# Two AdaLN blocks on one core: six weight tiles of the second feed-forward placed in other attention groups, the first group's weight loads ahead of its probabilities, and selected tiles behind additions

## The chip, the cores and the metric

The kernel runs on one NeuronCore of a Trainium2 chip. The metric is the device time of one execution in microseconds; of the kernel before it is the median of three executions.

## What is computed

Two transformer blocks with adaptive layer norm, over x of shape (4, 512, 512), float32. Block 0 attends over 32 query "heads" of width 16 inside each token and has a clustered feed-forward; the change touches only its last tiles. Block 1 is a grouped-query causal attention and a gated feed-forward whose weights are integers:

```python
q = (hidden_states @ w_q).reshape(B, S, Hkv, g, D)      # 32 query heads, 8 kv heads, D = 128
k = (hidden_states @ w_k).reshape(B, S, Hkv, D)
v = (hidden_states @ w_v).reshape(B, S, Hkv, D)
scores = jnp.einsum('bqhgd,bkhd->bhgqk', q, k) * scale
scores = jnp.where(causal, scores, -jnp.inf)
probs = jax.nn.softmax(scores.astype(jnp.float32), axis=-1)
attn = jnp.einsum('bhgqk,bkhd->bqhgd', probs, v)
attn = attn.reshape(B, S, Hq * D) @ w_o
...
w = wq.astype(jnp.float32) * scale[:, None]             # gate, up and down alike
h = jax.nn.silu(gate) * up
```

## The kernel before, in words

Each float32 factor of a product is split into a rounded high part and the remainder (low part); a product is two or three matmuls of such parts. GpSimd splits the attention's weights, ScalarE writes high parts, VectorE low parts.

**Groups and units.** Block 1's attention goes over 16 groups: two pairs of batch rows, 8 key/value heads each (`NKV = 8`). A group has 8 units (2 batch rows by 4 query heads, `UNITS`). `over_groups` (L1399) writes every engine's program: groups 0, 1, 2 as such; 3 to 6 as a loop that also turns chunks of the second pair's input (`turns`); 7 (`LAST_0`) and 8 (`NKV`) as such; 9 to 14 as a loop; 15 as such. The loop 9 to 14 and group 15 carry weight tiles (`keeps`).

**A unit u on TensorE** (`body`, L1953): `scores(u)`, the query projection of unit u + 2 (L1846), an output projection `out_project` (L1912), which in units 0 to 4 is of the group before and in 6 and 7 of this one, in unit 5 the key projection of the next group, and the value product `outputs(u - 2)` (L1894). **VectorE** (L2405): `maxima(u)` (L2355), `o_low(u - 3)` (L2385), `inverses(u)`, `p_low(u - 2)` (L2379), the transposes of the probabilities within 32x32 blocks (L2371), `q_low(u + 2)`, and `add_out` (L2390), which adds the output projection to the accumulator `acc`. **ScalarE** (L2177): `o_high(u - 3)`, `exps(u)` (L2132), `scale_rows(u)`, `q_high(u + 2)`, `p_high(u - 1)` (L2151).

**SyncE's queue** (`body`, L1557) issues every transfer in program order, and each waits for its semaphore there. Per unit: `turned_blocks<-tp` (L1568) takes the blocks out to memory, 640 KB, and once they have landed four loads `pd<-turned_blocks` (L1581) bring them back in their turned places; `p_high` reads `pd`. Per group: the next group's `wk_in` and `wv_in` (`load_next`, L1488, L1490) behind unit 0, `wq_next` (`load_next_q`, L1494) behind unit 1, `wo_in` (`load_out`, L1501) behind unit 2, and the group's values out and back (L1506, L1517). The landing place of the first batch row's values is head 0 of `wo_in`, that of the second is `wk_in`.

**Weight tiles.** The feed-forward's 42 tiles of 128x512 integers (14 chunks of gate, up, down) are turned ahead of time, into `turned_weights` in memory. One tile is a load to `xr` on SyncE (L1540, L1543), the conversion on ScalarE behind `q_high` and ahead of `p_high` (L2200), a transpose on VectorE to `hf_chunk` (`turn_tile`, L2484), and four stores of 64 KB (L1549), which SyncE issues behind the unit's `pd`. `TILE_UNITS` (L1447) puts six into each of groups 9 to 15, in units 1, 2, 3, 5, 6 and 7. The load is issued one unit ahead.

**Around group 8** the first pair's accumulator is gated by GpSimd and stored (`store_out`, L1555), one or two tiles a unit; GpSimd then clears it (L1736), and VectorE waits for `cleared` in unit 6 before its first `add_out` of the group. **In groups 0 to 2** VectorE also finishes eight rows tiles of block 0 (`later_tile`, L774 to L777, at the units of `tile_of`, L754), and in unit 6 of group 2 the variances of these (`variances_2`, L784), in unit 7 a reciprocal (L2426). **Group 15** has, from unit 5 on, the loads of the feed-forward's first inputs (`xt<-x_mid`, L1564, `at_first<-attended`, L1572, 1 MB each) and of turned weights (`load_turned`, L1469) in the same queue.

## Time and profile before

| what | value |
|---|---|
| median of three executions | 1893.97 us (1892.65 to 1898.76) |
| the profiled execution's own time | 1899.11 us |
| its span | 1897.3 us |
| TensorE busy with matmuls | 1822.9 us, 96% |
| VectorE, ScalarE, GpSimd busy | 67%, 59%, 24% |
| mean granted TensorE clock | 0.983 of full speed |
| all DMA | 326.81 MB, mean 172 GB/s |

The profile is one execution; its span goes from the first to the last instruction. An engine's busy share is of the span. Groups 0 to 15 lie between about 207 and 1560 us, 83 to 86 us each; before them is block 0, behind them the feed-forward. "Idle before" in a timeline row is how long the engine had nothing running ahead of that row, and the name behind the arrow is what ended it.

### The profile page before, as it was taken

The numbers are of one execution on the slowest core, as the hardware profiler recorded it, in microseconds if no ns is written. First come the engines' busy times: TensorE is split into PE (matmuls) and PEld (weight loads), VectorE is DVE, ScalarE is ACT, GpSimd is POOL, SyncE is SP. The second block draws the span as 40 slices with busy tenths as digits, with TensorE's granted clock in tenths as the row PEclk, the third lists the DMA queues.
The fourth block names the chain that finished last, engine by engine and source line by source line (L and its number), as shares of the span: only waits on it lengthen the run. The fifth ranks groups of instructions, "written<-read, shape, count | busy, mean of one in ns | idle before, by whom it ended". The sixth has DMA issues, their size and how long they took to land.

```text
span 1897.3 us, 29913 instructions
## 1 busy us (share of the span) xinstructions
PE 1822.9 (96%) x8895; PEld 1520.0 (80%) x8895; DVE 1278.7 (67%) x3024; ACT 1115.7 (59%) x2593; POOL 463.0 (24%) x458
## 2 busy tenths in 40 slices
PE   6898889999999999999999999999999979999999
PEld 4465678888888888888888888888888867888887
DVE  5488667877677676767677777777777766544533
ACT  5464665657566666656666666767676654433331
POOL 3113341222524142323413131230313032010000
PEclk9799999999999999999999999999999989999999
DMA  9203466675655656576767767676776686413010
GB/s 351 78 23 116 130 185 210 181 225 158 214 170 177 200 168 209 159 236 190 222 187 204 217 201 205 199 220 197 215 210 200 180 237 221 137 56 103 30 45 23
DMA packets 229380, 326.81 MB, mean 172 GB/s; under 512 B 25256, under 2 KB 156584, under 8 KB 228912
## 3 DMA queue, kind: packets, MB, share of 16 engines
q1 hardware_dynamic: 228768, 324.73, 56.6%
q8 instruction: 42, 0.69, 0.1%
q10 hardware_dynamic: 528, 1.05, 0.1%
q14 instruction: 42, 0.34, 0.1%
HBM read 198.29 MB, written 127.40 MB: 172 GB/s over the span
## 4 chain that ended last, share of the span: by engine, by line
PE 87%; DVE 4%; ACT 3%; DMA 2%; issue 2%; POOL 1%; SPq 1%; DVEq 0%; ACTq 0%; POOLq 0%
PE ps L1846 25%; PE ps L1912 17%; PE ps L2031 11%; PE ps L1894 10%; PE ps L1879 9%; PE ps L2013 5%; PE ps L1131 1%; DMA turned_blocks<-tp 1%; PE ps L1898 1%; PE ps L1876 1%; PE ps L120 1%; ACT probs L2132 1%; PE ps L1068 1%; PE ps L1099 1%; DVE stats L780 1%
## 5 line engine op out<-in xcount | busy, mean ns | idle before, releaser
L1846 PE MATMUL ps<-hA,wq 128*128 128x512 f32 x1536 | 385.8, 400 | 2.2 <-DVE qT L2330 2.2
L1912 PE MATMUL ps<-wo,oT 128*128 128x512 f32 x1536 | 369.5, 391 | 5.5 <-issue 3.2
L2355 DVE CUSTOM_DVE_ANT_0 ps<-ps,mask 128x512 f32<-128x512 f32 (+3 forms) x512 | 236.0, 523 | 162.0 <-PE ps L1879 161.7
L1912 PEld LDWEIGHTS ps<-wo,oT 128*128 128x128 f32 x1536 | 288.3, 188 | 68.9 <-issue 7.0
L2151 ACT ACTIVATE pt<-pd 128x1280 fp32r<-128x1280 f32 x128 | 163.0, 1274 | 280.6 <-PE ps L1894 255.7
L1846 PEld LDWEIGHTS ps<-hA,wq 128*128 128x128 f32 x1536 | 279.1, 188 | 58.6 <-issue 2.5
L2132 ACT ACTIVATE probs<-ps,nmax 128x512 f32<-128x512 f32 (+3 forms) x512 | 262.7, 531 | 89.5 <-DVE nmax L2355 89.2
L1894 PE MATMUL ps<-pt,V 128*128 128x512 f32 (+2 forms) x1152 | 255.4, 351 | 18.5 <-DVE pt L2379 18.5
L2140 ACT ACTIVATE probs<-probs,rinv 128x512 f32<-128x512 f32 (+3 forms) x512 | 246.3, 552 | 41.8 <-DVE rinv L2361 41.8
L1894 PEld LDWEIGHTS ps<-pt,V 128*128 128x128 f32 x1152 | 198.3, 192 | 47.5 <-issue 22.3
L1879 PE MATMUL ps<-kT,qT 128*128 128x512 f32 (+2 forms) x1152 | 225.2, 340 | 0.0
L1879 PEld LDWEIGHTS ps<-kT,qT 128*128 128x128 f32 x1152 | 198.8, 189 | 20.2
L2371 DVE STREAM_TRANSPOSE tp<-probs 128x384 f32<-128x384 f32 (+2 forms) x512 | 208.0, 444 | 4.6 <-DMA turned_blocks<-tp 2.9
L2379 DVE TENSOR_TENSOR pt<-pd,pt 128x1280 fp32r<-128x1280 f32 x128 | 194.1, 1516 | 1.5 <-ACT pt L2151 1.5
L2031 PE MATMUL ps<-fT,gw 128*128 128x512 f32 x448 | 110.9, 390 | 1.2 <-DVE dgb L2517 1.2
L2031 PE MATMUL ps<-fT,uw 128*128 128x512 f32 x448 | 110.6, 389 | 0.0
L2132 ACT ACTIVATION_READ_ACCUMULATOR probs<-ps,nmax 128x1 f32 x512 | 107.2, 209 | 0.0
L2390 DVE TENSOR_TENSOR acc<-acc,ps 128x512 f32<-128x512 f32 x128 | 85.3, 667 | 29.0 <-PE ps L1912 26.3
L1717 POOL CAST wo<-wo_in 128x512 fp32r<-128x512 f32 x64 | 56.8, 888 | 176.9 <-PE ps L1912 175.9
L1710 POOL CAST wk<-wk_in 128x512 fp32r<-128x512 f32 x15 | 9.7, 644 | 368.2 <-PE ps L1846 350.9
L2031 PEld LDWEIGHTS ps<-fT,gw 128*128 128x128 f32 x448 | 83.9, 188 | 18.8 <-DVE dgb L2517 1.4
L2031 PEld LDWEIGHTS ps<-fT,uw 128*128 128x128 f32 x448 | 84.1, 188 | 17.4
(241 smaller groups left out, 2614.9 us busy)
## 6 DMA issues: line engine op xcount, KB each, us to landing
turned_blocks<-tp SPq DMA_DIRECT2D x128, 640.0 KB, 3.3
pd<-turned_blocks SPq DMA_DIRECT2D x512, 160.0 KB, 3.3
wq_next<-in_L_attn_w_q_dram SPq DMA_DIRECT2D x16, 1024.0 KB, 6.9
wo_in<-in_L_attn_w_o_dram SPq DMA_DIRECT2D x16, 1024.0 KB, 7.3
wm<-in_L_wmod_dram SPq DMA_DIRECT2D x6, 2048.0 KB, 14.3
turned_weights<-hf_chunk SPq DMA_DIRECT2D x168, 64.0 KB, 2.5
turned_values<-tv SPq DMA_DIRECT2D x32, 256.0 KB, 3.4
xh_m<-turned_weights SPq DMA_DIRECT2D x28, 256.0 KB, 3.4
```

The source lines that it names most:

```text
L1846: last = nc.tensor.matmul(ps[:, bank, :], w[i][:, c, cols], hT[k][:, c, b * S:(b + 1) * S], start=(c == 0 and n == 0), stop=(c == DC - 1 a ...
L1879: last = nc.tensor.matmul(dst, qT[x_][:, u % 2, (i - 1) * P:i * P], kT[y_][:, b, 0:KEYS[i]], start=(k == 0), stop=(k == 2))
L1894: last = nc.tensor.matmul(by_quadrant(ps[:, BANK_O, kt * P:]), V[x_][:, b, kt, :], blocks(pt[y_][:, :, first:end]), start=(n == 0 and k == ...
L1912: last = nc.tensor.matmul(ps[:, bank, :], oT[x_][:, b, h, r * P:(r + 1) * P], wo[y_][:, h, :], start=(h == 0 and n == 0), stop=(h == GQ - ...
L2013: last = nc.tensor.matmul(ps[:, t, :], hd[j][k][:, t * P:(t + 1) * P], ww[j][2][:], start=(j == 0 and k == 0), stop=(j == FC - 1 and k == 1))
L2031: last = nc.tensor.matmul(ps[:, 2 * (j % 2) + k, :], ww[j][k][:, c, :], fT[x_][:, c, :], start=(c == 0 and x_ == 0), stop=(c == DC - 1 and ...
L2132: nc.scalar.activation(pe_[:, PO[i]:PO[i] + KEYS[i]], ps[:, BANK_S + bank, col:col + KEYS[i]], ACT.Exp, bias=nmax[:, u % 2, i:i + 1], scal ...
L2140: nc.scalar.activation(v, v, ACT.Identity, scale=rinv[:, u % 2, i:i + 1]).then_inc(scaled, 1)
L2151: nc.scalar.activation(flat(pt[0][:]), flat(pd[:, u % 2]), ACT.Copy).then_inc(phi_done, 1)
L2355: nc.vector.tensor_tensor_reduce(out=v, in0=v, in1=mask[:, TB * P - KEYS[i]:], scale=-1.0, scalar=3e38, op0=ALU.add, op1=ALU.min, accum_ou ...
L2371: last = nc.vector.transpose(out=to[:, t:t + 3 * whole - 2:3], in_=p[:, 0:whole])
L2379: nc.vector.tensor_tensor(flat(pt[1][:]), flat(pd[:, u % 2]), flat(pt[0][:]).bitcast(F32), ALU.subtract).then_inc(plo_done, 1)
```

## The change

1. **Tiles.** Groups 9 to 14 keep six each (`INNER`). The six others go to units 3 and 5 of group 7, 6 and 7 of group 8, and 1 and 2 of group 15 (`TILE_UNITS`); so two of the last group's six stay there and four go earlier. Ahead of group 7's, SyncE waits for `later_stored`.
2. **Group 0's loads.** `load_next`, `load_next_q` and heads 1 to 3 of `wo_in` are issued ahead of unit 0; head 0 follows at unit 2, where all of `wo_in` was loaded. GpSimd waits for both parts.
3. **VectorE's order.** In units 0 to 3 `add_out` goes ahead of `later_tile`. Group 2's variances go from unit 6, ahead of `inverses`, to the end of unit 5; the reciprocal goes to the end of unit 7.

```diff
-                    body(NG - 1, False, True)
+                    body(NG - 1, False)
...
-                TILE_UNITS = {False: (), True: (1, 2, 3, 5, 6, 7)}
+                INNER = range(NKV + 1, NG - 1)
+                TILE_UNITS = {LAST_0: (3, 5), NKV: (6, 7), NG - 1: (1, 2)}
+                INNER_UNITS = (1, 2, 3, 5, 6, 7)
...
+                def units_of(g, keeps):
+                    return INNER_UNITS if keeps else TILE_UNITS.get(g, ()) if isinstance(g, int) else ()
...
+                def step_of(g, i):
+                    q = {LAST_0: 0, NKV: 2, NG - 1: 4}[g] + i
+                    return FC - 2 + q // 3, q % 3
...
-                        def load_out(g):
+                        def load_out(g, heads):
                             reached(sp, wo_split, GQ * g)
-                            sp.sem_inc(waits_seen, 1)
-                            sp.wait_ge(vt_ready, PAIR * g + 1)
-                            sp.dma_start(wo_in[:], wo_v[bass.ds(g % NKV, 1)].rearrange("g p h n -> p (g h) n")) \
+                            sp.dma_start(wo_in[:, heads], wo_v[bass.ds(g % NKV, 1), :, heads].rearrange("g p h n -> p (g h) n")) \
                                 .then_inc(wo_ld, 16)
...
+                            if at_group(g, 0):
+                                load_next(g)
+                                load_next_q(g)
+                                sp.wait_ge(mid_stored, 16 * PAIR * TB)
+                                sp.wait_ge(xh_2, 3)
+                                load_out(g, slice(1, GQ))
...
-                                if at_group(g, 0) and u == 0:
-                                    sp.wait_ge(mid_stored, 16 * PAIR * TB)
-                                    sp.wait_ge(xh_2, 3)
...
+                                    if at_group(g, LAST_0):
+                                        sp.wait_ge(later_stored, 32 * PAIR * DC)
+                                    load_tile(g, units_of(g, keeps).index(u + 1))
...
-                                if u == 0 and more:
+                                if u == 0 and more and not at_group(g, 0):
                                     load_next(g)
-                                if u == 1 and more:
+                                if u == 1 and more and not at_group(g, 0):
                                     load_next_q(g)
...
                                 if u == 2:
-                                    load_out(g)
+                                    sp.sem_inc(waits_seen, 1)
+                                    sp.wait_ge(vt_ready, PAIR * g + 1)
+                                    load_out(g, slice(0, 1) if at_group(g, 0) else slice(0, GQ))
...
-                                    pool.wait_ge(wo_ld, 16 * g + 16)
+                                    pool.wait_ge(wo_ld, 16 * g + 32)
...
-                                if at_group(g, FIRST_T - 1) and u == 6:
-                                    dve.wait_ge(x2_done, NT)
-                                    variances_2(dve, range(PAIR * TB, NT), var_2)
-                                if at_group(g, FIRST_T - 1) and u == 7:
-                                    dve.wait_ge(std_late, 1)
-                                    nc.vector.reciprocal(rstd_2[:, TB * PAIR:], rstd_2[:, TB * PAIR:]).then_inc(std_late, 1)
                                 inverses(g, u)
...
+                                if u < 4 and not first:
+                                    add_out(g - 1, u + 2)
                                 if first and u == 2:
                                     hit_gates(dve)
                                 if tile_of(g, u) is not None:
                                     later_tile(dve, tile_of(g, u))
-                                if u < 4 and not first:
-                                    add_out(g - 1, u + 2)
+                                if at_group(g, FIRST_T - 1) and u == 5:
+                                    dve.wait_ge(x2_done, NT)
+                                    variances_2(dve, range(PAIR * TB, NT), var_2)
```

SyncE's queue, group 0, units 0 to 2, before; `wk_in`, `wv_in`, `wq_next` and `wo_in` from the inputs are the weights of the next group and the output weights:

```order
L1506 DMA turned_values<-tv 128x512
L1568 DMA turned_blocks<-tp 128x1280
L1581 DMA pd<-turned_blocks 32x4x320 x4
L1517 DMA wo_in<-turned_values 32x4x128 x4
L1488 DMA wk_in<-in_L_attn_w_k_dram 128x4x128
L1490 DMA wv_in<-in_L_attn_w_v_dram 128x4x128
L1568 DMA turned_blocks<-tp 128x1280
L1581 DMA pd<-turned_blocks 32x4x320 x4
L1494 DMA wq_next<-in_L_attn_w_q_dram 128x4x512
L1568 DMA turned_blocks<-tp 128x1280
L1581 DMA pd<-turned_blocks 32x4x320 x4
L1501 DMA wo_in<-in_L_attn_w_o_dram 128x4x512
```

The same stretch now:

```order
L1505 DMA wk_in<-in_L_attn_w_k_dram 128x4x128
L1507 DMA wv_in<-in_L_attn_w_v_dram 128x4x128
L1511 DMA wq_next<-in_L_attn_w_q_dram 128x4x512
L1515 DMA wo_in<-in_L_attn_w_o_dram 128x3x512
L1520 DMA turned_values<-tv 128x512
L1594 DMA turned_blocks<-tp 128x1280
L1607 DMA pd<-turned_blocks 32x4x320 x4
L1531 DMA wo_in<-turned_values 32x4x128 x4
L1594 DMA turned_blocks<-tp 128x1280
L1607 DMA pd<-turned_blocks 32x4x320 x4
L1594 DMA turned_blocks<-tp 128x1280
L1607 DMA pd<-turned_blocks 32x4x320 x4
```

Four loads stand ahead of the first turned blocks, and only head 0 of `wo_in` comes behind the last row shown.

SyncE's queue in group 15 from unit 5 on, before (`xr` and `hf_chunk` are the tile's two buffers, `xh_m` takes turned weights back):

```order
L1564 DMA xt<-x_mid 128x4x512
L1568 DMA turned_blocks<-tp 128x1280
L1572 DMA at_first<-attended 128x4x512
L1581 DMA pd<-turned_blocks 32x4x320 x4
L1549 DMA turned_weights<-hf_chunk 32x4x128 x4
L1543 DMA xr<-in_L_ffn_down_wq_dram 128x4x128
L1568 DMA turned_blocks<-tp 128x1280
L1469 DMA xh_m<-turned_weights 128x512 x2
L1581 DMA pd<-turned_blocks 32x4x320 x4
L1549 DMA turned_weights<-hf_chunk 32x4x128 x4
L1543 DMA xr<-in_L_ffn_down_wq_dram 128x4x128
L1568 DMA turned_blocks<-tp 128x1280
```

And now:

```order
L1590 DMA xt<-x_mid 128x4x512
L1594 DMA turned_blocks<-tp 128x1280
L1598 DMA at_first<-attended 128x4x512
L1607 DMA pd<-turned_blocks 32x4x320 x4
L1594 DMA turned_blocks<-tp 128x1280
L1486 DMA xh_m<-turned_weights 128x512 x2
L1607 DMA pd<-turned_blocks 32x4x320 x4
L1594 DMA turned_blocks<-tp 128x1280
```

The stores and the loads of the tiles are gone from between the blocks.

VectorE, group 2, from unit 5's tile to the inverses of unit 6, now; before, the rows L784 and L787 stood directly ahead of the last one:

```order
L776 TENSOR_TENSOR xr<-xr,hf_chunk 128x512
L777 BN_STATS stats<-xr 128x6
L784 BN_AGGR mv_4<-stats 128x2 x8
L787 TENSOR_SCALAR mv_4<-mv_4 128x8
L2383 ISA ps,nmax<-ps,mask 128x512
...
L2374 TENSOR_TENSOR V_289<-wk_in,V_288 128x384
L2413 TENSOR_TENSOR oT_286<-ps,oT_285 128x512
L2353 TENSOR_TENSOR kT_276<-ps,kT_275 128x512
L2389 RECIPROCAL rinv<-rsum 128x4
```

The averages of the statistics now run ahead of the unit's maxima and of `o_low`.

## Rows read from the trace of the kernel before

**Rows 1.** Table of waits, TensorE: who waited for whom, total us, times, longest.

```profile
PE ps L1894 <- DVE pt L2379: 18.5, 9, 6.3
```

**Rows 2.** Timeline of TensorE, groups 0 and 1: start, length, instruction, idle before.

```profile
249.75 1.46 PE L1894 MATMUL ps<-pt,V 128*128 128x512 f32 x6 [1.89 <-DVE pt L2379]
...
262.05 1.60 PE L1894 MATMUL ps<-pt,V 128*128 128x512 f32 x6 [2.39 <-DVE pt L2379]
...
267.20 3.01 PE L1846 MATMUL ps<-hA,wq 128*128 128x512 f32 x12
...
338.96 1.38 PE L1894 MATMUL ps<-pt,V 128*128 128x512 f32 x6
...
348.06 1.38 PE L1894 MATMUL ps<-pt,V 128*128 128x512 f32 x6
...
351.58 3.02 PE L1846 MATMUL ps<-hA,wq 128*128 128x512 f32 x12
```

**Rows 3.** Timeline of TensorE, group 15, unit 7.

```profile
1552.52 2.58 PE L1894 MATMUL ps<-pt,V 128*128 128x512 f32 x6 [6.34 <-DVE pt L2379]
```

**Rows 4.** Windows: stretch, its length, busy us by engine, clock, DMA share, GB/s.

```profile
1094.00:1177.00 83.00, 83.00 (x415) 71.34 (x414) 60.22 (x154) 55.04 (x141) 20.62 (x19) 1.00 0.69 198
264.00:265.00 1.00, 1.00 (x6) 0.90 (x5) 0.01 (x1) 0.18 (x1) 0.00 (x0) 0.50 0.59 246
200.00:210.00 10.00, 9.93 (x55) 8.56 (x56) 2.82 (x8) 7.52 (x11) 5.16 (x4) 1.00 0.00 0
```

**Rows 5.** Chain that ended last, in order of time: start, us, what.

```profile
215.04 2.92 DMA turned_blocks<-tp
...
230.98 7.92 DMA turned_blocks<-tp
...
242.09 9.51 DMA turned_blocks<-tp
...
1530.83 6.92 DMA turned_blocks<-tp
```

**Rows 6.** DMA issues of the whole program: count, KB each, median us to landing.

```profile
turned_blocks<-tp SPq DMA_DIRECT2D x128, 640.0 KB, 3.3
pd<-turned_blocks SPq DMA_DIRECT2D x512, 160.0 KB, 3.3
wq_next<-in_L_attn_w_q_dram SPq DMA_DIRECT2D x16, 1024.0 KB, 6.9
```

**Rows 7.** Timeline of SyncE's queue, group 0: start and length of the issue.

```profile
229.09 0.43 SPq L1494 DMA_DIRECT2D wq_next<-in_L_attn_w_q_dram  x1
```

**Rows 8.** Timelines of VectorE and ScalarE, group 0, unit 4.

```profile
244.16 0.70 DVE L2355 CUSTOM_DVE_ANT_0 ps<-ps,mask 128x512 f32<-128x512 f32 x1
...
244.22 1.28 ACT L2151 ACTIVATE pt<-pd 128x1280 fp32r<-128x1280 f32 x1 [4.74 <-DMA pd<-turned_blocks]
...
245.88 0.68 ACT L2132 ACTIVATE probs<-ps,nmax 128x512 f32<-128x512 f32 x1
```

**Rows 9.** Timeline of ScalarE, group 15, units 6 and 7.

```profile
1545.88 0.63 ACT L2200 ACTIVATE xr<-xr 128x512 f32<-128x512 int32 x1 [7.88 <-DMA xr<-in_L_ffn_down_wq_dram]
...
1548.64 0.69 ACT L2132 ACTIVATE probs<-ps,nmax 128x512 f32<-128x512 f32 x1 [0.49 <-DVE nmax L2355]
```

**Rows 10.** Timeline of GpSimd ahead of group 0.

```profile
196.61 1.29 POOL L475 TENSOR_TENSOR wq<-wq_next,wq 128x512 fp32r<-128x512 f32 x1
```

**Rows 11.** Timeline of SyncE's queue, group 15, unit 5.

```profile
1537.77 3.01 SPq L1581 DMA_DIRECT2D pd<-turned_blocks  x4
```

**Rows 12.** Timelines of GpSimd and TensorE, group 8.

```profile
953.85 3.79 POOL L1736 MEMSET acc<- 128x512 f32 x8 [7.56 <-DMA attended<-acc]
...
963.00 1.47 PE L1894 MATMUL ps<-pt,V 128*128 128x512 f32 x6 [0.49 <-DVE pt L2379]
```

**Rows 13.** Timeline of TensorE, group 1, unit 2.

```profile
312.49 3.02 PE L1912 MATMUL ps<-wo,oT 128*128 128x512 f32 x12 [0.47 <-DVE oT L2385]
```

**Rows 14.** Timeline of VectorE, group 2, unit 6.

```profile
440.29 0.63 DVE L784 BATCH_NORM_AGGREGATE mv<-stats 128x2 f32<-128x6 f32 x8
```

More of the change, by code:

```diff
@@ L1443, in adaln_two_blocks @@
                 AHEAD = 2
-                TILE_UNITS = {False: (), True: (1, 2, 3, 5, 6, 7)}
+                INNER = range(NKV + 1, NG - 1)
+                TILE_UNITS = {LAST_0: (3, 5), NKV: (6, 7), NG - 1: (1, 2)}
+                INNER_UNITS = (1, 2, 3, 5, 6, 7)
                 TILES = 3 * FC
-                assert 2 * (NG - (NKV + 1)) == FC
+                assert 2 * len(INNER) == FC - 2 and 2 * len(TILE_UNITS) == 3 * 2
                 turned_w = nc.dram_tensor("turned_weights", [FC, P, 3, D], F32, kind="Internal").ap()
+                w1 = [w.rearrange("(j p) i -> j p i", p=P) for w in (gate_wq, up_wq)]
+                d1 = down_wq.rearrange("(o p) (j i) -> j p o i", p=P, i=P)
+                t1 = turned_w.rearrange("j (b r) k (a x) -> j k a r b x", r=QD, a=NQD)
                 w2 = [w.rearrange("(m e p) i -> e m p i", e=2, p=P) for w in (gate_wq, up_wq)]
@@ L2449, in body @@
                                     add_out(g, u - 6)
+                                if at_group(g, FIRST_T - 1) and u == 7:
+                                    dve.wait_ge(std_late, 1)
+                                    nc.vector.reciprocal(rstd_2[:, TB * PAIR:], rstd_2[:, TB * PAIR:]).then_inc(std_late, 1)
                         def statistics(r, tile, t):
```

42 lines of the change are left out of this document (24 added, 18 removed).

## The prediction

> **What bounds the kernel now.** I read the table of waits first: TensorE is busy 96% of the span, and what it waits for longest, 18.5 us in nine times, is the low half of the turned probabilities (`p_low`) ahead of the value product [rows 1]. So the question is where those nine lie. TensorE's timeline puts nearly all of them at the two ends of the attention: in group 0 value products wait 1.89 and 2.39 us [rows 2], in group 15 one waits 6.34 us [rows 3]. In the steady groups between them it is busy all the time (83.00 of 83 us, six tiles of other work among it [rows 4]). What the stalls cost beyond the wait is seen in the same timeline: from the value product at 262.05 to the next query projection go 5.15 us (267.20), from that at 348.06 only 3.52 us (351.58) [rows 2]. The work is the same; from 264 to 265 us the granted clock is 0.50, which is 1.2 GHz [rows 4], and 1.6 us are the price.
>
> *Group 0, how the wait comes about.* The turned blocks go to memory and come back. In the chain of waits the way out takes 7.92 us at 230.98 and 9.51 us at 242.09 [rows 5], against a median of 3.3 us over the program [rows 6]. Directly ahead of these two stand, in SyncE's queue, the next `wq`, issued at 229.09 [rows 7], and `wo`, 1 MB each, and such a load takes 6.9 us [rows 6]. ScalarE then sits idle 4.74 us until `pd` is there, at 244.22 [rows 8]. And between 200 and 210 us nothing moves: DMA share 0.00, 0 GB/s [rows 4].
>
> *Group 15.* ScalarE is in order. In unit 6 its conversion of a weight tile waits 7.88 us for the tile's load, until 1545.88 [rows 9], and the split of `pd` and the exponentials of unit 7 stand behind it; `p_low(5)` needs VectorE's inverses, and those need these exponentials. The value product starts at 1552.52 after 6.34 us of nothing [rows 3].
>
> **The change, part by part.** Terms are against the profiled execution (1899.11 us, span 1897.3); it lies 5.1 us above the median of 1893.97, and I take the difference the terms make off the median.
>
> *1. Group 0's loads ahead of its probabilities.* `wk`, `wv`, `wq` and three quarters of `wo` (2.25 MB) are issued by about 200 us, as soon as the splits have read the old ones; the last split of `wq` ends at 197.9 [rows 10]. At the rate of [rows 6] (1 MB in 6.9 us) the 1.75 MB of `wq` and `wo` that cannot go before that take some 12 us one after the other and are in by 210 to 212; the first turned blocks are issued at 215.04 and, with nothing beside them, take 2.92 us [rows 5]. They are hidden by a stretch in which the queue is empty [rows 4], and what they'd cost without that cover is the delay they cause now. What stays inside is 256 KB of `wo`, issued behind unit 2's `pd`. The gain, step by step:
> - `pd` of unit 2 lands near 239.3 (230.98 + 3.3 + 3.3 and the issue of four, 1.7 us) instead of 244.22. What ends the wait now is VectorE's first maximum of unit 4, at 244.16, 0.70 long [rows 8]: exponentials start at about 244.9 instead of 245.88. `outputs(2)` follows them by 3.9 us (245.88 to 249.75 [rows 2, 8]), so it starts 1.0 earlier, at 248.8.
> - From there TensorE is bound by its own work. The same unit, two products with a key projection between them, takes 9.10 us without a wait (338.96 to 348.06 [rows 2]). `outputs(3)` starts at 248.8 + 9.1 = 257.9 instead of 262.05: 4.2 us in all. Its blocks, issued 2 us earlier and unhindered, land by 248.
> - The lower clock behind it goes: 1.6 us.
> Together **5.8 us**. The waits of units 0 to 2 stay, since they are the latency of the first blocks, not contention. Bounds: nothing, if a different wait comes in at once, and 5.8 plus the remaining 1 us of wait.
>
> *2. Tiles out of the last group.* Four of six tiles leave units 3, 5, 6, 7 (their loads, the four stores of each, ScalarE's conversion, VectorE's transpose); units 1 and 2 keep theirs. What is late next in unit 7? Not ScalarE's queue but `pd` of unit 5. Its way out takes 6.92 us [rows 5], because `xt` and `at_first`, 1 MB each, are issued around it and still are; the four loads back go from 1537.77 on and take 3.01 us to issue [rows 11]. Last issue 1540.0, landing 3.3 us later [rows 6]: 1543.3. From the split of `pd` to the exponentials go 1.66 us (244.22 to 245.88 [rows 8]) and from these to the value product 3.88 (1548.64 to 1552.52 [rows 3, 9]): 1543.3 + 1.7 + 3.9 = 1548.9. Gain **3.7 us**. Below it can be nothing (the landing later than I think), above it is 6.34, the wait as a whole, since TensorE has nothing else to do there; I stay with 3.7, as it follows from rows of this place. All behind it (statistics, `root`, the transposes of the feed-forward input, the placed weights) hangs on this chain or on SyncE, whose queue loses 16 stores and 4 loads, and moves with it.
>
> By the Trainium skill (*DMA: Bandwidth & Descriptors*, Anatomy of one DMA) a transfer takes about 2.0 us and its bytes at 436 GB/s, 3.5 us for these 640 KB; from 1537.8 that would be a landing at 1541.3 and an estimated gain of 5.7 instead of 3.7. The trace doesn't agree: a quarter of it took 3.3 us at the median [rows 6], where the formula has 2.4, and so I stay with the rows.
>
> *3. The same four tiles in groups 7 and 8.* Same instructions, other cover. In group 7 I cost them at nothing: the steady groups carry six such tiles each with TensorE full. Group 8 has less cover: VectorE may not add to the accumulator before GpSimd has cleared it, GpSimd starts that at 953.85, when the stores issued in unit 5 are in, and TensorE already waits 0.49 us for it at 963.00 [rows 12]. The new load goes ahead of exactly these stores: 0.43 us of issue (as for `wq` [rows 7]) and about 0.5 of transfer, straight into that wait. Loss **0.9 us**, bounded by nothing and by 1.7 (one load's issue and 256 KB at the rate of [rows 6] without any overlap).
>
> *4. Additions ahead of selected tiles (units 1, 3).* The tile waits for its load anyway, the addition now fills that time. VectorE comes 0.6 us earlier to unit 2; there TensorE waits 0.47 us for `o_low` at 312.49 [rows 13]: gain **0.5**. At u = 3 no wait is there to take away. In unit 5 there is no addition, so nothing moves.
>
> *5. Group 2's variances, from unit 6 to the end of unit 5.* The averages take 0.63 us [rows 14], with the small addition behind them about 0.7, and now stand ahead of the maxima and of `o_low(3)`, which TensorE's output projection needs with no slack. `inverses` gains it back, but the projection is earlier in the queue. Loss **0.7** (0 to 0.8). The reciprocal that moves behind unit 7's addition is 0.2 us and nobody on the path needs it.
>
> Sum: 5.8 + 3.7 + 0.5 − 0.9 − 0.7 = **8.4 us**. Predicted time 1893.97 − 8.4 = **1885.6 us**, 0.44% faster. A measurement of this kernel can tell 0.3%, 5.7 us, from no change, so one failed main term is enough to lose the sign.
>
> **The rivals.**
> - *Group 0 gains half.* With the loads gone, ScalarE's chain (split, high half of the output, exponentials, scaling) follows the product so closely that another wait comes in. For: it already ends the wait of unit 4, by 1 us. Against: units of the same length in group 1 have no wait. 8.4 − 4.2 = 4.2: 1889.8.
> - *The last group's wait only moves.* The blocks stand behind 2 MB of `xt` and `at_first`, and the ScalarE wait hid that. For: 6.92 us out. Against: 6.9 us out, 3.0 to issue and 3.3 back end before 1544, and ScalarE was held until 1545.88. 8.4 − 3.7: 1889.3.
> - *The last group's wait goes whole*: `pd` lands before it is needed, since the queue is emptier by the tile's stores. 8.4 + 2.6 = 11.0: 1883.0. Here the skill's formula above points this way.
> - *It doesn't do what it says*: the weights, although early, are still moving at 215. It decides if the queue runs under 2.25 MB in 20 us. Gain 2.6 without term 1: 1891.4.
> - *Slower.* The tiles in groups 7 and 8 hold ScalarE there as they did in group 15: conversion stands ahead of the split of `pd`. It decides once a tile's load lands as late as the one that held ScalarE 7.88 us [rows 9], behind `later_turned` (2 MB) or the stores. Four tiles at 3.7 us each are 14.8: 1893.97 − 8.4 + 14.8 = 1900.4. Against: these loads are issued a whole unit ahead, and in the steady groups they land in time.
>
> **How the numbers follow.** Forecast 0.52, last wait whole 0.08, group 0 half 0.18, last wait only moved 0.12, does nothing early 0.05, slower 0.05. Faster by over 0.3% are the first two and the better edge of the third: 0.62; slower 0.05; the same 0.33. The range reaches from 1882.0 (near the best case) to 1891.5 (the case without term 1) and leaves out about 2 in 10, with the spread of the median of about 2 us.
>
> **What would show it.** In group 0 the way out of the blocks of units 2 and 3 is near 3.3 us and the product near 258 has no wait and no slow stretch. In group 15 no conversion after unit 2, and the value product of unit 7 waits about 2.7 us instead of 6.34. In group 8 the clearing starts about 0.9 later and the 0.49 grows to about 1.4. Near 440 a wait of about 1 us ahead of the output projection. Wrong would be: blocks still above 5 us in units 2 and 3; a wait in group 7; a group 15 wait unchanged.

## The result and the profile after

The changed kernel took 1890.73 us (median of 20 executions, 1882.78 to 1900.17) against 1898.64 us (20 executions, 1889.58 to 1909.47) for the kernel before on the same chip. The ratio is 0.9962 with a 95% interval of 0.9944 to 0.9981: 0.38% faster, on 1893.97 us 7.2 us (3.6 to 10.6). Two more comparisons later gave 0.9959 (0.9941 to 0.9976) and 0.9959 (0.9943 to 0.9975), 7.8 us each. Predicted were 8.4.

The profiled execution took 1897.18 us, its span is 1895.5 us at a mean clock of 0.983, as before. So this pair of profiles shows only 1.8 us of difference, which is the first thing to explain.

The table of waits for TensorE in the kernel after:

```profile
PE ps L1922 <- DVE pt L2407: 12.2, 7, 3.9
...
PE ps L1940 <- DVE oT L2413: 5.2, 6, 2.1
```

Before, `p_low` was waited for 18.5 us, 6.3 at most [rows 1]; now 12.2 and 3.9. But a second row has grown: output projections (L1940) wait 5.2 us for `o_low`, 2.1 at most, where in the kernel before the same row was

```profile
PE ps L1912 <- DVE oT L2385: 2.2, 4, 1.0
```

SyncE's queue of the kernel after in group 0, units 2 and 3 (the blocks out and the loads back), and TensorE's timeline in groups 0 to 2:

```profile
235.52 0.34 SPq L1594 DMA_DIRECT2D turned_blocks<-tp  x1
...
238.48 1.73 SPq L1607 DMA_DIRECT2D pd<-turned_blocks  x4
...
243.55 0.34 SPq L1594 DMA_DIRECT2D turned_blocks<-tp  x1
...
248.04 1.75 SPq L1607 DMA_DIRECT2D pd<-turned_blocks  x4
```

```profile
252.33 1.46 PE L1922 MATMUL ps<-pt,V 128*128 128x512 f32 x6 [0.98 <-DVE pt L2407]
...
261.51 1.38 PE L1922 MATMUL ps<-pt,V 128*128 128x512 f32 x6
...
265.03 3.02 PE L1874 MATMUL ps<-hA,wq 128*128 128x512 f32 x12
...
311.94 4.61 PE L1940 MATMUL ps<-wo,oT 128*128 128x512 f32 x12 [2.09 <-DVE oT L2413]
...
442.41 3.00 PE L1940 MATMUL ps<-wo,oT 128*128 128x512 f32 x12 [1.35 <-issue]
```

The way out of unit 2's blocks, from its issue to the issue of the loads that wait for it, takes 2.96 us (235.52 to 238.48; before 7.92 [rows 5]), that of unit 3 4.5 (before 9.51). The 1.89 us of wait have become 0.98, the 2.39 are gone [rows 2], and so is the slow stretch behind them: from 261.51 to the query projection at 265.03 go 3.52 us, where they were 5.15. Group 1 shows the opposite: its third output projection waited 0.47 us [rows 13] and took 3.02; now it waits 2.09 and takes 4.61, at a granted clock of 0.59 between 312 and 316 us.

Group 15 and group 8 of the kernel after (SyncE, ScalarE and TensorE; GpSimd and TensorE):

```profile
1534.01 0.34 SPq L1594 DMA_DIRECT2D turned_blocks<-tp  x1
...
1538.74 1.75 SPq L1607 DMA_DIRECT2D pd<-turned_blocks  x4
```

```profile
1545.74 1.28 ACT L2179 ACTIVATE pt<-pd 128x1280 fp32r<-128x1280 f32 x1 [4.56 <-DMA pd<-turned_blocks]
```

```profile
966.17 1.47 PE L1922 MATMUL ps<-pt,V 128*128 128x512 f32 x6 [1.67 <-DVE pt L2407]
...
1551.69 2.55 PE L1922 MATMUL ps<-pt,V 128*128 128x512 f32 x6 [3.93 <-DVE pt L2407]
```

```profile
957.04 3.80 POOL L1764 MEMSET acc<- 128x512 f32 x8 [8.75 <-DMA attended<-acc]
```

In group 15 no conversion stands between; ScalarE now waits 4.56 us for `pd` itself, and the value product waits 3.93 us instead of 6.34 [rows 3]. In group 8 the wait grew from 0.49 to 1.67 [rows 12].

**Reading two profiles of the same length.** Each operation of TensorE can be found in both timelines, and the difference of its two starts, followed through the program, tells where time is gained. At the first scores of group 0 (207.37 us before) the kernel after is already 4.64 us late. It was 4.78 us late at 180 us, ahead of the first of the early loads (194.92 us in the kernel after), so this is code that the change doesn't touch. From there to the end it gains 6.5 us.

### The profile page after: what moved, and what is told of

It is laid out like the page before. It is cut to its first block, busy times and chain, and to the rows that moved or that the text cites. A ratio compares the mean times of both kernels' runs of the same rounds, so it can differ in the third digit from the quotient of the medians.

```text
span 1895.5 us, 29920 instructions
## 1 busy us (share of the span) xinstructions
PE 1823.4 (96%) x8895; PEld 1515.3 (80%) x8895; DVE 1278.8 (67%) x3024; ACT 1115.1 (59%) x2593; POOL 461.4 (24%) x458
## 3 DMA queue, kind: packets, MB, share of 16 engines
q10 hardware_dynamic: 528, 1.05, 0.1%
## 4 chain that ended last, share of the span: by engine, by line
PE 85%; DVE 5%; ACT 4%; DMA 2%; issue 2%; POOL 1%; SPq 1%; DVEq 0%; ACTq 0%; POOLq 0%
PE ps L1874 24%; PE ps L1940 17%; PE ps L2059 11%; PE ps L1922 10%; PE ps L1907 9%; PE ps L2041 5%; PE ps L1926 1%; PE ps L1904 1%; PE ps L1131 1%; ACT probs L2160 1%; PE ps L1061 1%; PE ps L120 1%; DMA turned_blocks<-tp 1%; DVE pt L2407 1%; DMA hf_chunk<-later_dense 1%
## 5 line engine op out<-in xcount | busy, mean ns | idle before, releaser
L1940 PE MATMUL ps<-wo,oT 128*128 128x512 f32 x1536 | 369.8, 391 | 9.1 <-DVE oT L2413 5.2
L1940 PEld LDWEIGHTS ps<-wo,oT 128*128 128x128 f32 x1536 | 288.3, 188 | 73.1 <-issue 8.2
L1922 PE MATMUL ps<-pt,V 128*128 128x512 f32 (+2 forms) x1152 | 252.4, 348 | 12.5 <-DVE pt L2407 12.2
```

The costliest lines, as they stand in the source:

```text
L1922: last = nc.tensor.matmul(by_quadrant(ps[:, BANK_O, kt * P:]), V[x_][:, b, kt, :], blocks(pt[y_][:, :, first:end]), start=(n == 0 and k == ...
L1940: last = nc.tensor.matmul(ps[:, bank, :], oT[x_][:, b, h, r * P:(r + 1) * P], wo[y_][:, h, :], start=(h == 0 and n == 0), stop=(h == GQ - ...
```

## The experiments

Each row of this table is one profile; the changed kernel has three (changed, change_again, change_third). The table, worked out from the timelines of TensorE, gives what each takes more (+) or less (−) than the profiled execution of before, in us: up to the first scores of group 0 ("head"), then between matching starts, which in the kernel before lie at 207.37, 288.10 (group 1, unit 0), 430.37 (group 2, unit 5), 471.62, 950.53, 981.27 (group 8), 1529.29 and 1573.21 (both in group 15). From 981.27 to 1529.29 and behind 1573.21 all are within 0.2, but for one stall of 1.48 in loads_alone. The −1.46 to +0.17 from 472 to 951 arise ahead of 790 us, where no instruction differs, and their cause is open; from 790 to 951, which holds group 7 with its tiles, no profile moves by more than 0.1.

| profile | ratio (95%) | head | group 0 | groups 1, 2 | g 2, u 6 | 472 to 951 | group 8 | group 15 |
|---|---|---|---|---|---|---|---|---|
| changed | 0.9962 | +4.64 | −6.80 | +3.59 | +1.00 | −0.43 | +1.18 | −4.90 |
| change_again | 0.9959 | +1.16 | −3.81 | +0.83 | +1.02 | −1.06 | +0.81 | −7.76 |
| change_third | 0.9959 | +0.11 | −5.21 | +1.77 | +0.98 | 0.00 | +0.72 | −7.78 |
| loads_alone | 0.9980 (0.9963 to 0.9998) | +0.41 | −5.41 | +3.69 | −0.06 | −1.46 | −0.10 | −1.27 |
| tiles_alone | 0.9972 (0.9956 to 0.9988) | −5.62 | −1.10 | +8.15 | +0.01 | −0.42 | +0.64 | −7.05 |
| order_alone | 0.9989 (0.9973 to 1.0005) | +4.31 | −1.30 | +2.17 | −0.06 | +0.17 | +1.09 | −1.80 |
| selected_loads_early | 0.9927 (0.9905 to 0.9949) | −1.00 | −5.43 | −1.72 | +0.99 | −0.59 | +1.25 | −7.44 |
| variances_back | 0.9947 (0.9930 to 0.9965) | +0.93 | −6.25 | +4.07 | −0.05 | −0.27 | +0.84 | −8.30 |
| stores_before_tile | 0.9930 (0.9904 to 0.9956) | −3.36 | −5.40 | +2.44 | +1.02 | −0.47 | −0.13 | −4.13 |
| three_together | 0.9939 (0.9915 to 0.9962) | −6.71 | −5.68 | −1.70 | −0.06 | −0.49 | −0.21 | −8.33 |
| three_again | 0.9939 (0.9917 to 0.9960) | +5.43 | −5.46 | −1.70 | −0.05 | −1.32 | −0.19 | −7.42 |
| first_attended_late | 0.9947 (0.9927 to 0.9967) | −0.37 | −3.96 | −1.72 | −0.06 | +0.03 | −0.12 | −4.32 |
| additions_behind | 0.9927 (0.9906 to 0.9948) | −1.69 | −5.52 | −1.72 | −0.05 | −0.28 | −0.20 | −7.84 |

The head, where TensorE does the same in all, spans 12.1 us between profiles (−6.71 to +5.43). A single pair of spans can't show a change of 8 us here; the columns can.

### One part at a time

After the first profile my theory was that the wait at 311.94 is a cost of the early loads: TensorE comes earlier to a selected tile whose load lands when it lands.

**loads_alone**: the kernel before with this and the matching `load_out` and its waits.

```diff
+                            if at_group(g, 0):
+                                load_next(g)
+                                load_next_q(g)
+                                sp.wait_ge(mid_stored, 16 * PAIR * TB)
+                                sp.wait_ge(xh_2, 3)
+                                load_out(g, slice(1, GQ))
```

> The kernel before with the first group's loads alone moved (wk, wv, wq and three quarters of wo ahead of unit 0); tiles and VectorE's order as before. Theory: the group gains the 6.8 us that it gained in the full change, and the wait ahead of group 1's third output projection is a cost of this very part: TensorE comes about 2 us earlier while the selected tile's load lands when it lands, so VectorE is late. Expected there: a wait of 2.0 to 3.0 us instead of 0.47, and a net of 6.8 - 3 = about 4 us, 1890.0 against 1893.97; ratio 0.9975 to 0.9985. Rival: the wait comes from the addition that now stands ahead of the tile; then it stays at about 0.5 us here, the net is 6.8 us and the ratio 0.9964.

Its timelines of SyncE and TensorE:

```profile
198.81 0.37 SPq L1494 DMA_DIRECT2D wq_next<-in_L_attn_w_q_dram  x1
200.52 0.37 SPq L1498 DMA_DIRECT2D wo_in<-in_L_attn_w_o_dram  x1
...
231.58 0.34 SPq L1571 DMA_DIRECT2D turned_blocks<-tp  x1
234.54 1.73 SPq L1584 DMA_DIRECT2D pd<-turned_blocks  x4
```

```profile
309.70 3.02 PE L1913 MATMUL ps<-wo,oT 128*128 128x512 f32 x12 [2.68 <-DVE oT L2386]
```

The loads are issued at 199 and 201 us, the way out takes 2.96 us, and the group gains 5.41 us. The wait in group 1 is 2.68 us, just as the theory wanted, and the ratio is right too (0.998). Taken by itself this run would have settled the matter wrongly.

**tiles_alone**: the changed kernel with parts 2 and 3 undone, shown here against the kernel before.

```diff
-                    body(NG - 1, False, True)
+                    body(NG - 1, False)
...
+                TILE_UNITS = {LAST_0: (3, 5), NKV: (6, 7), NG - 1: (1, 2)}
+                INNER_UNITS = (1, 2, 3, 5, 6, 7)
```

> The kernel before with the tiles alone moved (groups 7, 8 and 15); loads and VectorE's order as before. Theory: the last group gains 4 to 5 us as in the full change (the wait of unit 7 goes from 6.34 to 3.9 us and the slow stretch behind it shortens), group 8 loses 1.1 us, groups 0 to 2 are as before; net 3 to 4 us, ratio 0.998. Rival: the last group's gain needed the earlier arrival through the other parts, or was a matter of one execution; then unit 7 waits over 5 us and the ratio is 1.000.

TensorE in groups 1, 2 and 15:

```profile
307.98 4.60 PE L1936 MATMUL ps<-wo,oT 128*128 128x512 f32 x12 [2.68 <-DVE oT L2409]
...
397.36 4.60 PE L1936 MATMUL ps<-wo,oT 128*128 128x512 f32 x12 [2.68 <-DVE oT L2409]
...
1548.89 1.46 PE L1918 MATMUL ps<-pt,V 128*128 128x512 f32 x6 [1.05 <-DVE pt L2403]
```

The gain of the last group is real, and larger than expected: 7.05 us, with 1.05 us of wait left. Groups 0 to 2 aren't as before, against what was expected: groups 1 and 2 take 8.15 us more. And the theory on group 1 falls: here neither loads nor VectorE's order are changed, and both projections wait 2.68 us, with a slow stretch behind each.

**order_alone**: `add_out(g - 1, u + 2)` ahead of `later_tile` for u < 4, nothing else.

```diff
+                                if u < 4 and not first:
+                                    add_out(g - 1, u + 2)
                                 if first and u == 2:
                                     hit_gates(dve)
                                 if tile_of(g, u) is not None:
                                     later_tile(dve, tile_of(g, u))
-                                if u < 4 and not first:
-                                    add_out(g - 1, u + 2)
```

> The kernel before with only the addition ahead of the selected tile in units 0 to 3. The prediction's term: the wait of 0.47 us ahead of group 1's third output projection goes. Theory now: it stays within 0.2 us of 0.47, since VectorE stood idle 3.6 us for the tile's load anyway and gets the addition's 0.6 us back only behind it; the gain is 0 to 0.5 us and the ratio 1.000. Rival (the order does harm): the wait grows to 1 us or more.

It waits 0.50 us in group 1 (as before) and 2.08 us in group 2 (none before). The ratio doesn't tell it from 1. What the order is worth can't be read from this run alone, since the tile's load lands at a different time in each profile; the table below separates the two.

**change_again**: no edit.

> The changed kernel once more, on the same chip as the three above. Theory: the wait ahead of group 1's third output projection is 1.8 to 2.4 us again, so it is the schedule and not one execution's luck; ratio 0.996. Rival (chance): it is under 1 us this time. The stretch ahead of the attention, where no instruction differs, may start the group up to 5 us earlier or later than in the first profile.

Group 1's projection waits 0.58 us this time: chance, the rival. **change_third**, run later with the same code:

> The changed kernel a third time. Theory: what differs between profiles of one kernel is the head (up to 5 us), the third output projections of groups 1 and 2 (0.5 to 2.7 us each) and group 15's unit 7; the places of the change itself repeat: from the group's start to its end group 0 takes 4 to 7 us less than in the first profile of before, the wait near 440 us is 1.3 to 1.4 and that in group 8 1.3 to 1.8 us. Ratio 0.996. Rival: these move as well, and the terms can't be read from single profiles.

No wait there in group 1, below the 0.5 to 2.7 us expected, and 2.48 us in group 2. The places of the change itself repeat: 1.00, 1.02 and 0.98 us in unit 6 of group 2, 1.18, 0.81 and 0.72 in group 8.

**What flips in group 1.** VectorE's rows of the kernel after, then of loads_alone and of change_again: the tile's first operation with the wait for the load, its second, and in the first two fences the addition, which stands ahead of the tile in the kernel after and behind it in loads_alone.

```profile
300.96 0.67 DVE L2418 TENSOR_TENSOR acc<-acc,ps 128x512 f32<-128x512 f32 x1
305.74 0.91 DVE L774 SCALAR_TENSOR_TENSOR hf_chunk<-hf_chunk,qsel,hit_gate 128x512 f32<-128x512 f32 x1 [4.11 <-DMA hf_chunk<-later_dense]
306.68 1.66 DVE L776 TENSOR_TENSOR xr<-xr,hf_chunk 128x512 f32<-128x512 f32 x1
```

```profile
302.81 1.00 DVE L774 SCALAR_TENSOR_TENSOR hf_chunk<-hf_chunk,qsel,hit_gate 128x512 f32<-128x512 f32 x1 [4.60 <-DMA hf_chunk<-later_dense]
303.85 1.66 DVE L776 TENSOR_TENSOR xr<-xr,hf_chunk 128x512 f32<-128x512 f32 x1
...
306.15 0.67 DVE L2391 TENSOR_TENSOR acc<-acc,ps 128x512 f32<-128x512 f32 x1
```

```profile
304.59 0.75 DVE L774 SCALAR_TENSOR_TENSOR hf_chunk<-hf_chunk,qsel,hit_gate 128x512 f32<-128x512 f32 x1 [3.43 <-DMA hf_chunk<-later_dense]
305.37 0.98 DVE L776 TENSOR_TENSOR xr<-xr,hf_chunk 128x512 f32<-128x512 f32 x1
```

GpSimd in the kernel after, the split of `wk`:

```profile
305.49 0.61 POOL L1738 CAST wk<-wk_in 128x512 fp32r<-128x512 f32 x1 [39.94 <-PE ps L1874]
306.18 1.62 POOL L1740 TENSOR_TENSOR wk<-wk_in,wk 128x512 fp32r<-128x512 f32 x1
```

The tile starts when its load lands. The scores of unit 2 and, 0.36 us later, GpSimd's split start when TensorE has done the key projection. Tile's start less the scores' start, over the nine profiles in which the load is last in its unit:

```
                    addition   tile - scores   L776   projection waits
change_third        ahead          -0.98       0.69        0
before              behind         -0.48       0.69       0.47
order_alone         ahead          -0.13       0.98       0.50
change_again        ahead          -0.05       0.98       0.58
variances_back      ahead          +0.49       1.66       2.08
loads_alone         behind         +0.51       1.66       2.68
tiles_alone         behind         +0.52       1.66       2.68
stores_before_tile  ahead          +0.58       1.66       2.08
after               ahead          +0.61       1.66       2.09
```

Once the tile starts behind the scores, its second operation meets GpSimd's subtraction, takes 1.66 us instead of 0.69, and GpSimd's takes 1.62 instead of 1.29 [rows 10]. From change_again to variances_back the tile is 0.54 us later and the wait 1.5 us longer; in three of the five late cases 1.6 us at the lower clock come on top. The Trainium skill (*SBUF — State Buffer*, Who interferes with whom) says that a VectorE instruction with two SBUF inputs contends with a GpSimd instruction that reads SBUF; these rows agree, 0.69 against 1.66 us. That they meet is shown by the rows; the port as the cause wasn't tried apart.

The same table shows what the addition's place is worth when the tile is late: 2.08 us of wait with the addition ahead, 2.68 with it behind, 0.60 us at the same lateness. Group 2 repeats it: 2.08 in order_alone against 2.68 in tiles_alone, and 0.84 in variances_back (tile 0.20 us behind the scores) against 1.42 in loads_alone (0.18).

### Taking the causes away

**selected_loads_early**:

```diff
                                              tp[:].rearrange("p b k -> p (b k)")).then_inc(bounced[u % 2], 16)
+                                if u < 7 and not at_group(g, 0) and tile_of(g, u + 1) is not None:
+                                    load_later(sp, tile_of(g, u + 1))
...
-                                if u < 7 and tile_of(g, u + 1) is not None:
-                                    if at_group(g, 0):
-                                        sp.wait_ge(spilled, SPILLS)
+                                if at_group(g, 0) and u < 7 and tile_of(g, u + 1) is not None:
+                                    sp.wait_ge(spilled, SPILLS)
                                     load_later(sp, tile_of(g, u + 1))
```

> The changed kernel, with the loads of the selected tiles (groups 1 and 2) issued right behind the unit's turned blocks, ahead of pd, the values and the next weights, instead of last. Theory: the waits ahead of the third output projection of groups 1 and 2 (0.5 to 2.7 and 0.65 to 2.7 us in the profiles so far) are VectorE held by a tile whose load lands 4.5 to 5.4 us after its issue; issued 5 to 8 us earlier, the tile waits for nothing, its second operation takes 0.69 us and no longer meets GpSimd's split of wk (1.66 us), and both waits are under 0.5 us. Gain against the changed kernel 1 to 4 us by execution, ratio to the kernel before 0.994 to 0.9955. Rival A: the tile's 512 KB, ahead of pd, only delay pd; the waits turn into waits for p_low of the same size and the ratio is 0.996 or more. Rival B: VectorE is full there without any wait for a load; then the waits stay over 1 us.

SyncE and VectorE, group 1, units 0 and 1:

```profile
287.21 0.32 SPq L1594 DMA_DIRECT2D turned_blocks<-tp  x1
287.57 0.72 SPq L764 DMA_DIRECT2D xr<-x_mid  x1
288.34 0.79 SPq L765 DMA_DIRECT2D hf_chunk<-later_dense  x1
290.43 1.74 SPq L1609 DMA_DIRECT2D pd<-turned_blocks  x4
```

```profile
297.30 0.73 DVE L774 SCALAR_TENSOR_TENSOR hf_chunk<-hf_chunk,qsel,hit_gate 128x512 f32<-128x512 f32 x1
298.07 0.69 DVE L776 TENSOR_TENSOR xr<-xr,hf_chunk 128x512 f32<-128x512 f32 x1
```

The tile waits for nothing and ends before the split begins (301.22). The stretch of groups 1 and 2 takes −1.72 us, and in all five profiles with this edit −1.70 to −1.72, where the nine others lie between 0 and +8.15 with a mean of +2.97 (before, with its 0, is the luckiest of them). The edit is worth 4.7 us against that mean, and 4.3 against the five of them in which groups 1 and 2 differ from the changed kernel's in no more than the variances (mean +2.54). Neither rival held, and the ratio is below what the theory gave.

**variances_back**: part 3's second half undone.

```diff
+                                if at_group(g, FIRST_T - 1) and u == 6:
+                                    dve.wait_ge(x2_done, NT)
+                                    variances_2(dve, range(PAIR * TB, NT), var_2)
...
                                 inverses(g, u)
...
-                                if at_group(g, FIRST_T - 1) and u == 5:
-                                    dve.wait_ge(x2_done, NT)
-                                    variances_2(dve, range(PAIR * TB, NT), var_2)
```

> The changed kernel with group 2's variances back in unit 6 ahead of the inverses, and the reciprocal in unit 7 ahead of them. Prediction's term 5: 0.7 us of loss were due to the move. Theory: the wait near 440 us (1.35 and 1.37 us in two profiles of the changed kernel, 0.25 in the one of before) goes back under 0.4 us; gain 1.1 us, ratio 0.9955, which alone can't be told from 0.996. Rival: the wait is made by something else (the selected tile of unit 5) and stays over 1 us.

```profile
438.57 2.96 PE L1940 MATMUL ps<-wo,oT 128*128 128x512 f32 x12 [0.20 <-issue]
```

The wait, 1.35 us in the kernel after (442.41), is 0.20. The five profiles with the variances moved lose 1.00 us in this stretch (0.98 to 1.02), the nine without it −0.04.

VectorE around the same place, before and then after:

```profile
436.26 0.69 DVE L777 BATCH_NORM_STATS2 stats<-xr 128x6 f32<-128x512 f32 x1
436.87 0.68 DVE L2355 CUSTOM_DVE_ANT_0 ps<-ps,mask 128x512 f32<-128x512 f32 x1
...
440.95 0.17 DVE L787 TENSOR_SCALAR mv<-mv 128x8 f32<-128x8 f32 x1
```

```profile
437.65 0.69 DVE L777 BATCH_NORM_STATS2 stats<-xr 128x6 f32<-128x512 f32 x1
438.38 0.64 DVE L784 BATCH_NORM_AGGREGATE mv<-stats 128x2 f32<-128x6 f32 x8
439.05 0.44 DVE L787 TENSOR_SCALAR mv<-mv 128x8 f32<-128x8 f32 x1
439.41 0.69 DVE L2383 CUSTOM_DVE_ANT_0 ps<-ps,mask 128x512 f32<-128x512 f32 x1
```

From the start of the tile's last operation to the unit's first maximum go 0.61 us before and 1.76 after, 1.15 more. The small addition behind the averages (L787) takes 0.44 us in its new place and 0.17 in the old one.

**stores_before_tile**: in group 8 `load_tile` behind the unit's `store_out`.

```diff
-                                if u + 1 in units_of(g, keeps):
+                                if u + 1 in units_of(g, keeps) and not at_group(g, NKV):
...
                                         store_out(0, t)
+                                    if u + 1 in units_of(g, keeps):
+                                        load_tile(g, units_of(g, keeps).index(u + 1))
```

> The changed kernel with group 8's tile loads issued behind the unit's stores of the accumulator instead of ahead of them. Prediction's term 3: the load's issue and bytes stand in front of the stores that GpSimd's clearing waits for. Theory: the wait ahead of the value product near 966 us (1.67 and 1.30 us in two profiles of the changed kernel, 0.49 before) falls to 0.4 to 0.8 us; ratio 0.9955. Rival: VectorE's and ScalarE's own work on the tile in unit 6 makes it; then it stays at 1.2 to 1.7 us.

GpSimd and TensorE, group 8:

```profile
947.94 3.80 POOL L1766 MEMSET acc<- 128x512 f32 x8 [7.40 <-DMA attended<-acc]
```

```profile
957.09 1.46 PE L1924 MATMUL ps<-pt,V 128*128 128x512 f32 x6 [0.35 <-DVE pt L2409]
```

GpSimd's wait for the stores is 7.40 us instead of 8.75, TensorE's 0.35 instead of 1.67. The five profiles with this edit stay between −0.12 and −0.21 us; the six with the tile ahead lose 0.91 on average. One of the three kernels without tiles there, order_alone, lost 1.09 as well (GpSimd waited 8.07 us), so the load ahead makes a loss usual that otherwise happens sometimes. The ratio, 0.9930, is lower than the 0.9955 expected and than the 1 us of this place explains; the other 4 to 5 us aren't traced to a place.

**three_together** and **three_again**: the three edits in one kernel.

> The three edits above together in the changed kernel. Theory: 1 to 4 us of the selected tiles, 1.1 of the variances and 0.8 of the stores add up, since they lie in different groups: 3 to 6 us below the changed kernel, ratio to the kernel before 0.993 to 0.995. Rival: the gains overlap with other waits further on (TensorE only reaches the same landings earlier), and the ratio is 0.9955 or more.

> The three edits together once more, on the same chip as the changed kernel. Theory: no wait over 0.3 us ahead of the output projections of groups 1 and 2 nor in group 8, whatever the head does; 4 to 6 us below the changed kernel, ratio to the kernel before 0.9915 to 0.994. Rival: 0.9955 or more, the first good profile (1874.1 us) was its early head.

The gains add up by place, in both. The first one's profiled execution took 1875.78 us and the second's 1888.25; 12.1 us of the difference lie in the head. The ratio is 0.9939 both times, as either theory had it, though against change_third that is 3.8 us by the ratios (2.6 by the two medians on one chip) and not 4 to 6.

**first_attended_late**: three_together, and `at_first` behind `pd` in unit 5 of group 15.

```diff
-                                if not more and u == 5:
-                                    sp.wait_ge(stored, 16 * NP)
-                                    sp.dma_start(at_first[:], att_t[0]).then_inc(ld_at_first, 16)
...
                                                  turn_d[u % 2, :, :, b_, :].rearrange("a i k -> i a k")).then_inc(landed[u % 2], 16)
+                                if not more and u == 5:
+                                    sp.wait_ge(stored, 16 * NP)
+                                    sp.dma_start(at_first[:], att_t[0]).then_inc(ld_at_first, 16)
```

> The three edits, and in the last group the 1 MB load of at_first issued behind unit 5's pd instead of between its turned blocks and its pd. The prediction's term 2 took these 2 MB (xt and at_first) for what holds pd of unit 5. Theory: the way out of these blocks takes 3 to 3.5 us instead of 4.4, pd lands 1 to 2 us earlier, the value product of unit 7 waits under 0.6 us instead of 1.05 to 3.9, and the group gains 1 to 2 us; if at_first then lands too late, the wait ahead of the next batch's transposes (2.3 us) grows by as much. Rival: the wait of unit 7 is ScalarE's and VectorE's chain behind TensorE's value product of unit 5; then nothing moves.

SyncE in group 15 from the loads back of unit 5 on (the blocks were issued at 1524.64):

```profile
1529.31 1.74 SPq L1606 DMA_DIRECT2D pd<-turned_blocks  x4
1531.09 0.43 SPq L1610 DMA_DIRECT2D at_first<-attended  x1
1532.92 0.34 SPq L1594 DMA_DIRECT2D turned_blocks<-tp  x1
1533.30 1.79 SPq L1486 DMA_DIRECT2D xh_m<-turned_weights  x2
1540.76 1.75 SPq L1606 DMA_DIRECT2D pd<-turned_blocks  x4
```

Neither had it. The way out of unit 5 takes 4.67 us as ever (4.41 in change_third, with `at_first` beside it), so `at_first` wasn't what held it; but now it stands ahead of unit 6's blocks, whose way out takes 7.8 us (1532.92 to 1540.76; 4.3 in change_third), and the group gains 4.32 us instead of 7 to 8.

**additions_behind**: three_together with order_alone's edit undone.

> The three edits, with the addition back behind the selected tile in units 0 to 3 as in the kernel before. Prediction's term 4: the addition ahead is worth 0.5 us. Theory: with the tile's load early VectorE waits for nothing there, both orders end at the same time, and no wait of groups 1 and 2 changes by over 0.2 us; ratio as three_again within 0.001. Rival: the addition ahead gives TensorE's bank back earlier, and undoing it costs 0.5 us or more in units 1 and 3.

Groups 1 and 2 take −1.72 us, as with the additions ahead. Term 4 is worth nothing once the tile doesn't wait.

**The best version.** The five kernels with the early selected loads have ratios of 0.9927 to 0.9947, each below the changed kernel's three (0.9959 to 0.9962). All are faster than the kernel before, with intervals below 1; against the changed kernel they are 2 to 7 us ahead by these ratios, with intervals that overlap it. The ratios don't credit the early loads by themselves: stores_before_tile and variances_back, without them, have 0.9930 and 0.9947. What does is the places, where the edits save the changed kernel 4.3 us at the selected tiles, 1.0 at the variances and about 1 at the stores. Which of the five is best isn't told.

## Why the prediction was right, and where it was not

The time came out as forecast, 7.2 to 7.8 us less against 8.4, and the causes held in direction. The terms:

1. **Group 0, predicted 5.8.** The mechanism is as described: the ways out fall to 3.0 and 4.5 us, the product near 258 has neither wait nor slow stretch. The eleven profiles with early loads take −5.36 us on average (−3.81 to −6.80), the three without −0.80 (0 to −1.30). The term is 4.6; it was mis-sized by 1.2, of which 0.8 is that the profile of before had the slowest group 0 of its three.
2. **Group 15, predicted 3.7, bound 6.34.** Ten profiles with the tiles moved take −7.10 us on average (−4.13 to −8.33; first_attended_late, with another order there, is left out), the three without −1.02: 6.1 us. Two steps failed.
   - *The way out of unit 5's blocks, taken to stay at 6.92 us because of `xt` and `at_first`.* With both still there it takes 4.4 to 4.7 us in all ten (1534.01 to 1538.74 above), and 4.6 in order_alone, where the tiles haven't moved; so these two loads don't make 6.92, and one row was one draw. The four loads back are issued in 1.7 us instead of 3.0. In the kernel after, `pd` then lands 5.2 us behind the last issue instead of 3.3, the errors cancel, and the value product starts, less the 3.2 us by which this profile comes later to the group, at 1548.5 against 1548.9 forecast: luck. `pd` is what is late next in six of the ten (1.4 to 3.9 us of TensorE's wait left). In the other four ScalarE's last wait is for TensorE's own product, and 1.04 to 1.05 us are left:

```profile
1540.64 1.27 ACT L2179 ACTIVATE pt<-pd 128x1280 fp32r<-128x1280 f32 x1 [3.68 <-PE ps L1922]
```

   That is change_again. On average the product starts 4.4 us earlier than in the three without the tiles.
   - *The price of the wait.* Term 1 counted the lower clock behind its wait, term 2 didn't. In the kernel before the product behind the 6.34 us takes 2.58 us at a granted clock of 0.50, and from its start to the second output projection behind it go 9.11 us; in change_again the same six matmuls take 1.47 at 1.00, and the stretch 7.50:

```profile
1546.17 1.47 PE L1922 MATMUL ps<-pt,V 128*128 128x512 f32 x6 [1.05 <-DVE pt L2407]
...
1553.67 2.90 PE L1940 MATMUL ps<-wo,oT 128*128 128x512 f32 x12
```

   Seven of the ten have the 7.50; the kernel after has 9.05. Of the rivals, the wait that goes whole, to which I gave 0.08, was the nearest in its total. The 5.7 us worked out by the Trainium skill (*DMA: Bandwidth & Descriptors*, Anatomy of one DMA) is nearer to 6.1 than my 3.7 as well, but not for its reason: the page fits its formula to transfers issued by GpSimd, it gives 3.5 us for 640 KB, and in the six profiles where `pd` comes last it lands 5.5 to 7.6 us behind its first issue. The two loads of 1 MB weren't the limit, as first_attended_late shows for one of them; that of `xt` wasn't tried.
3. **Groups 7 and 8, predicted 0 and −0.9.** Nothing in group 7. In group 8 −0.91 on average with the tile ahead of the stores, −0.6 against the three without it, and stores_before_tile shows the load's place as the cause.
4. **Additions ahead, predicted +0.5.** The mechanism and the size hold where the selected tile is late: 0.60 us at the same lateness, in group 1 and again in group 2. What failed is the wait that it was to be taken from: the 0.47 us aren't a fixed part of the schedule but one draw of a landing, between 0 and 2.68 us in nine profiles. In the changed kernel's own profile the wait grew to 2.09, and once the tile's load is early the order is worth nothing, −1.72 us with and without.
5. **Variances, predicted −0.7 (0 to −0.8).** −1.04, outside the bound. The step mis-sized is the small addition's cost ahead of the maxima: VectorE comes 1.15 us later to them, of which the averages are 0.64, and the addition takes 0.44 us where 0.17 stood in the old place. Why it takes longer there is open.

By place terms 1, 2, 3 and 5 add to 4.6 + 6.1 − 0.6 − 1.0 = 9.1 us, within the interval of the measurement. So the total was right partly by luck: term 1 was too large by 1.2 us, term 2 too small by 2.4. What the prediction lacked is that the largest uncertain piece of the kernel lay in a place that it read as a wait of 0.47 us. What the change itself does to the landings in groups 1 and 2 isn't shown: the profiles differ there by more than any part of it.

## What to carry to other kernels

Where an engine waits for a load and others wait for that engine, one profile shows one draw: profile the same kernel two or three times before a wait of half a microsecond is made a term, and compare stretch by stretch, from one matching instruction to the next, so that a head that varies by 12 us drops out. Where a load is small and its data is needed by an in-order engine in the next unit, try issuing it first, not last: here that was worth 4.3 to 4.7 us, about as much as the change's early weight loads. Count the slow stretch behind a long wait with the wait: here it was 1.6 us. When a big wait is taken away, look at which wait would end second, and don't take the busiest queue for it.

## What the runs showed of the hardware

- VectorE's addition of two 128x512 tiles took 0.69 us alone and 1.66 beside GpSimd's subtraction of the same size, which took 1.62 instead of 1.29 us. So an engine that is 24% busy can hold VectorE, and TensorE behind it, about 1 us.
- After the same wait TensorE's clock fell in some executions and not in others: behind the 2.1 us in group 15 the output projection took 4.5 to 4.6 us in nine of the fourteen profiles and 3.0 in five, thus 4.56 us in change_again (granted clock 0.57 from 1534 to 1538, the lower level of 1.2 GHz for most of it) and 2.97 in the kernel after (1.00 from 1538 to 1541). Behind the 2.68 us in group 1 it was 3.02 in loads_alone, 4.60 in tiles_alone.
- The same 640 KB took 2.96 us out to memory with nothing beside them, 7.9 and 9.5 behind 1 MB issued 1.9 and 0.4 us ahead of them, and 7.8 behind 1 MB and beside two of the turned weights. With 1 MB issued 2.7 us ahead and 1 MB right behind, the same queue gave 6.9 us in the kernel before and 4.6 in order_alone.
